# The two last layer norms moved into the experts' loop, and the output written by scatters

## The diff under test

The sorted table's rows grow from 128 to 260 numbers: x, the block's input with the last bias added, a scaled epsilon, the expert's weight, and the number of the output row. They are cleared and filled at the start; padding rows carry a row number that lies out of bounds. All eleven pairs are loaded without waiting for the loop. The loop is written out, and in it each pair also forms the weighted sum, both norms, and two indirect scatters of finished rows into the output. The weighted sum is divided by one plus the token's weight, with epsilon scaled to match, so the routing weights are computed ahead of the slots. ScalarE takes the hidden normalising and the last scaling, and the transposed-x copy; the store, the second table and the gathers are gone. The addition of the bias on GpSimd runs after the first of four roots, not after the last.

```diff
+NPAIR = NS // 2
+NFT, NLD = 4, 2
+RW = 2 * C + 4
+CEPS, CSW, CROW = 2 * C, 2 * C + 1, 2 * C + 2
+NOWHERE = 1 << 20
...
+        XS = arena[:, 0:2 * NPAIR * RW].rearrange("p (m k c) -> p m k c", m=NPAIR, k=2)
...
-            sp.dma_start(xs_d.rearrange("(p n) c -> p (n c)", p=P), VS[:].rearrange("p a b c d -> p (a b c d)")[:, 0:NS * C]).then_inc(s_zf, 16)
+            for half in range(2):
+                sp.dma_start(xs_d[half * NPAIR * P:(half + 1) * NPAIR * P].rearrange("(p n) c -> p (n c)", p=P),
+                             VS[:].rearrange("p a b c d -> p (a b c d)")[:, 0:NPAIR * RW]).then_inc(s_zf, 16)
...
+            sp.dma_start(ROWID[:], consts["rowid"]).then_inc(s_id, 16)
...
+            sp.wait_ge(s_zf, 64)
+            sp.wait_ge(s_zb, 11)
+            sp.dma_start(xs_d.rearrange("(p n) c -> p n c", p=P)[:, :, 2 * C:], FILL[:]).then_inc(s_rf, 16)
...
+            for m in range(NPAIR):
+                if m >= NLD:
+                    sp.wait_ge(s_xs[m % NLD], 16 * (m // NLD))
+                sp.dma_start(XS[:, m], xs_d[2 * m * P:2 * (m + 1) * P].rearrange("(k p) c -> p k c", k=2)).then_inc(s_xs[m % NLD], 16)
...
-            nc.gpsimd.tensor_tensor(XN, XN, ROWS[:, 3, :].unsqueeze(1).broadcast_to([P, NT, C]), ALU.add).then_inc(s_xb, 1)
+                if i == 0:
+                    pool.wait_ge(s_we, 16 * 7)
+                    pool.wait_ge(s_scr[1], 16 * 12)
+                    nc.gpsimd.tensor_tensor(X1B, XN, ROWS[:, 3, :].unsqueeze(1).broadcast_to([P, NT, C]), ALU.add).then_inc(s_xb, 1)
+                    pool.wait_ge(s_id, 16)
+                    nc.gpsimd.tensor_copy(ROWX[:, :, CROW].bitcast(u32), ROWID[:]).then_inc(s_xb, 1)
...
-                nc.gpsimd.indirect_dma_start(xs_d, bass.IndirectOffsetOnAxis(SLOTI[:, n:n + 1], 0), X2[:, n, :], None).then_inc(s_sct, 16)
...
-            def gather(i):
-                for n in range(4 * i, 4 * i + 4):
-                    nc.gpsimd.indirect_dma_start(ACC[:, n, :], None, ys_d, bass.IndirectOffsetOnAxis(SLOTI[:, n:n + 1], 0)).then_inc(s_got[i], 16)
...
+                nc.gpsimd.indirect_dma_start(xs_d, bass.IndirectOffsetOnAxis(SLOTI[:, n:n + 1], 0), ROWX[:, n, :], None).then_inc(s_sct, 16)
+
+            def hidden_and_block_rstd(i):
+                u = i % 2
+                if i + 1 < NPAIR:
+                    pool.wait_ge(s_mvx, i + 2)
+                if i >= 2:
+                    pool.wait_ge(s_mv4, i - 1)
+                k = slice(0 if i + 1 < NPAIR else 2, 4 if i >= 2 else 2)
+                nc.gpsimd.tensor_scalar(VEX[:, u, k], MVX[:, u, k, 1], EPS, None, ALU.add).then_inc(s_vex, 1)
+                pool.wait_ge(s_vex, i + 2)
+                nc.gpsimd.tensor_tensor(RSX[:, u, k], VEX[:, u, k], NH[:, k], ALU.pow).then_inc(s_rsx, 1)
+
+            def sum_rstd(m):
+                pool.wait_ge(s_mv3, m + 1)
+                nc.gpsimd.tensor_tensor(VE3[:, m % 2], MV3[:, m % 2, :, 1], XS[:, m, :, CEPS], ALU.add).then_inc(s_ve3, 1)
+                pool.wait_ge(s_ve3, m + 1)
+                nc.gpsimd.tensor_tensor(RS3[:, m % 2], VE3[:, m % 2], NH[:, 0:2], ALU.pow).then_inc(s_rs3, 1)
+
+            def scatter_rows(m):
+                pool.wait_ge(s_f4, m + 1)
+                for k in range(2):
+                    nc.gpsimd.indirect_dma_start(out_rows, bass.IndirectOffsetOnAxis(XS[:, m, k, CROW:CROW + 1].bitcast(u32), 0), FT[:, m % NFT, k, :],
+                                                 None, bounds_check=NT * P - 1, oob_is_err=False).then_inc(s_os[m % NFT], 16)
+
+            for i in range(-1, NPAIR + 2):
+                hidden_and_block_rstd(i)
+                if 0 <= i - 1 < NPAIR:
+                    sum_rstd(i - 1)
+                if 0 <= i - 3 < NPAIR:
+                    scatter_rows(i - 3)
+            scatter_rows(NPAIR - 1)
...
+            x = tile_experts(mybir.EngineType.PE, 0, NS)
+            for m in range(2):
+                turn_x(m)
+            hidden(0)
+            turn_x(2)
+            hidden(1)
+            turn_hidden(0)
+            for i in range(NPAIR):
+                if i + 3 < NPAIR:
+                    turn_x(i + 3)
+                if i + 2 < NPAIR:
+                    hidden(i + 2)
+                output(i)
+                if i + 1 < NPAIR:
+                    turn_hidden(i + 1)
...
+            def hidden_normalise(m):
+                u, i = m % 2, m - 1
+                act.wait_ge(s_nbx, i + 2)
+                if m > 1:
+                    act.wait_ge(s_td, m - 1)
+                for k in range(2):
+                    o = nc.scalar.activation(HN[:, u, k, :], PS[:, u, k * F:(k + 1) * F], ACT.Identity,
+                                             scale=RSX[:, i % 2, k:k + 1], bias=NBX[:, i % 2, k:k + 1])
+                o.then_inc(s_nrm, 1)
...
+            def output_rows(m):
+                i = m + 2
+                act.wait_ge(s_nbx, i + 2)
+                for k in range(2):
+                    f = FT[:, m % NFT, k, :]
+                    o = nc.scalar.activation(f, f, ACT.Identity, scale=RSX[:, i % 2, 2 + k:3 + k], bias=NBX[:, i % 2, 2 + k:3 + k])
+                o.then_inc(s_f4, 1)
+
             nc.scalar.activation(RC[:, 1, 1:2], IDN[:, 0:1], ACT.Gelu)
+            for m in range(3):
+                copy_x(m)
+                if m == 1:
+                    hidden_normalise(0)
             act.wait_ge(s_te, 1)
+            x = tile_experts(mybir.EngineType.Activation, 0, NS)
+            for i in range(NPAIR + 2):
+                if i < NPAIR:
+                    gelu(i)
+                if i + 3 < NPAIR:
+                    copy_x(i + 3)
+                if i + 1 < NPAIR:
+                    hidden_normalise(i + 1)
+                if i >= 2:
+                    output_rows(i - 2)
...
+            link(tt(t8, OH[:, 0:NT], each(1), ALU.mult))
+            link(red(RSC, t8, ALU.add))
+            dve.wait_ge(s_ed, 1)
+            link(nc.vector.tensor_scalar(key1[:], expd[:], 1.0, None, ALU.add))
+            link(nc.vector.reciprocal(key2[:], key1[:]))
+            link(tt(top1[:], expd[:], key2[:], ALU.mult))
+            link(tt(WS[:], top1[:], key2[:], ALU.add))
+            link(nc.vector.tensor_scalar(diff[:], WS[:], 1.0, None, ALU.add))
+            link(nc.vector.reciprocal(QV[:], diff[:]))
+            link(tt(top1[:], RSC[:], WS[:], ALU.mult))
+            dve.wait_ge(s_scr[1], 16 * 12)
+            tt(ROWX[:, :, CSW], top1[:], QV[:], ALU.mult)
+            stt(ROWX[:, :, CEPS], QV[:], EPS, QV[:], ALU.mult, ALU.mult)
...
+            count = [0]
+
+            def taken(ins):
+                count[0] += 1
+                ins.then_inc(s_st2, 1)
+                dve.wait_ge(s_st2, count[0])
+
+            def hidden_statistics(m):
+                u = (m - 1) % 2
                 dve.wait_ge(s_h1, m + 1)
+                if m > 1:
+                    dve.wait_ge(s_vex, m - 1)
                 for k in range(2):
+                    o = nc.vector.bn_stats(ST2[:, m % 2, k, :], PS[:, m % 2, k * F:(k + 1) * F])
+                taken(o)
                 for k in range(2):
+                    o = nc.vector.bn_aggr(MVX[:, u, k, :], ST2[:, m % 2, k, :])
+                o.then_inc(s_mvx, 1)
+
+            def weighted_sum(m):
+                dve.wait_ge(s_y, m + 1)
+                dve.wait_ge(s_xs[m % NLD], 16 * (m // NLD + 1))
+                if m >= NFT:
+                    dve.wait_ge(s_os[m % NFT], 32 * (m // NFT))
                 for k in range(2):
+                    o = stt(FT[:, m % NFT, k, :], PS[:, 6 + m % 2, k * C:(k + 1) * C], XS[:, m, k, CSW:CSW + 1], XS[:, m, k, 0:C], ALU.mult, ALU.add)
+                o.then_inc(s_f1, 1)
+                dve.wait_ge(s_f1, m + 1)
+                for k in range(2):
+                    o = nc.vector.bn_stats(ST3[:, k, :], FT[:, m % NFT, k, :])
+                taken(o)
+                for k in range(2):
+                    o = nc.vector.bn_aggr(MV3[:, m % 2, k, :], ST3[:, k, :])
+                o.then_inc(s_mv3, 1)
+
+            def shifts(i):
+                u = i % 2
+                k = slice(0 if i + 1 < NPAIR else 2, 4 if i >= 2 else 2)
+                dve.wait_ge(s_rsx, i + 2)
+                stt(NBX[:, u, k], MVX[:, u, k, 0], -1.0, RSX[:, u, k], ALU.mult, ALU.mult).then_inc(s_nbx, 1)
+
+            def block_sum(m):
+                u = (m + 2) % 2
+                dve.wait_ge(s_mv3, m + 1)
+                for k in range(2):
+                    f = FT[:, m % NFT, k, :]
+                    o = stt(f, f, MV3[:, m % 2, k, 0:1], ROWS[:, 2, :], ALU.subtract, ALU.mult)
+                o.then_inc(s_f2, 1)
+                dve.wait_ge(s_rs3, m + 1)
+                dve.wait_ge(s_f2, 2 * m + 1)
+                for k in range(2):
+                    f = FT[:, m % NFT, k, :]
+                    o = stt(f, f, RS3[:, m % 2, k:k + 1], XS[:, m, k, C:2 * C], ALU.mult, ALU.add)
+                o.then_inc(s_f2, 1)
+                dve.wait_ge(s_f2, 2 * m + 2)
+                for k in range(2):
```

(257 more changed lines are left out.)

7 lines of the change are left out of this document (removed).

## What the kernel has to compute

```python
x = layernorm(src + attn) * n1_g + n1_b
top_v, top_i = top_k(x @ moe_gate_w + moe_gate_b, 2)
wts = softmax(top_v); chosen = max(top_i)             # one expert per token
h = gelu(ln(x @ w1[chosen] + b1) * ln_g + ln_b)       # 256 hidden columns
sel = (h @ w2[chosen] + b2) * res_scale[chosen] + x
y = layernorm(x + sel * sum(wts)) * n2_g + n2_b       # the first of the last two norms
out = layernorm(src + y)                              # the second
```

## Where the time went without the edit

| what | value |
| --- | --- |
| median of 3 runs (lowest to highest) | 481.58 us (480.77 to 481.95) |
| the profiled execution, its span | 482.26 us, 480.4 us |
| busy: TensorE, VectorE, ScalarE, GpSimd | 373.1, 280.6, 190.2, 118.2 us |
| first slots written, first scatter issued | 366.25 us, 366.73 us |
| first load of sorted rows issued; first transpose | 388.35 us; 390.41 us |
| from the transposes at 403.29 to those at 425.10, six pairs | 21.81 us |
| eight linked steps on VectorE that weigh the routing | 367.09 to 369.20 us, 0.17 to 0.29 us each |
| last rows of output ready, end of the span | 477.56 us, 480.4 us |

### Its profile

How to read it: one execution, slowest core, us unless ns; L and a number is a source line. 1 busy time by engine, 2 the same in 40 slices (tenths; PEclk the granted TensorE clock), 3 DMA queues, 4 the chain that set the end, 5 groups by cost and what they waited for, 6 DMA issues and landing times.

```text
span 480.4 us, 9394 instructions
## 1 busy us (share of the span) xinstructions
PE 373.1 (78%) x3261; PEld 271.1 (56%) x3262; DVE 280.6 (58%) x676; ACT 190.2 (40%) x388; POOL 118.2 (25%) x171
## 2 busy tenths in 40 slices
PE   6999999999999997799999999996741048882000
PEld 6799999999999984353444444444630026762000
DVE  0444443344444447579899999936968016650684
ACT  2333333433333324730777777772101004452014
POOL 7810000000000004541111111102233722232784
PEclk9899999999999999899999999998555558997555
DMA  6501111000012500496222223200000121211112
GB/s 177 168 29 29 30 28 28 21 7 28 28 28 77 186 1 0 131 281 252 67 72 71 72 70 70 70 24 1 0 1 16 55 72 33 76 44 48 46 40 76
DMA packets 36711, 30.68 MB, mean 64 GB/s; under 512 B 5510, under 2 KB 32486, under 8 KB 36300
## 3 DMA queue, kind: packets, MB, share of 16 engines
q1 hardware_dynamic: 35660, 28.23, 20.3%
q0 software_dynamic: 1024, 2.10, 1.3%
HBM read 18.05 MB, written 12.27 MB: 63 GB/s over the span
## 4 chain that ended last, share of the span: by engine, by line
PE 68%; DVE 13%; POOL 8%; issue 4%; ACT 3%; DMA 2%; SPq 0%; ACTq 0%; POOLq 0%; DVEq 0%
PE PS L836 8%; PE PS L687 5%; PE PS L907 5%; PE PS L706 5%; PE PS L711 5%; PE PS L673 5%; PE PS L724 4%; PE PS L730 4%; PE PS L820 4%; POOL STK L600 3%; POOL sorted_x L585 3%; DVE NM L1331 2%; PE PS L995 2%; PE PS L848 2%; PE PS L843 2%
## 5 line engine op out<-in xcount | busy, mean ns | idle before, releaser
L1027 ACT ACTIVATE ARENA<-PS 128x512 f32<-128x512 f32 (+1 forms) x96 | 58.0, 604 | 125.7 <-PE PS L687 42.6
L1138 ACT ACTIVATE PT<-PS 128x512 f32<-128x512 f32 x128 | 69.8, 601 | 38.6 <-PE PS L907 38.2
L1331 DVE TENSOR_REDUCE NM<-PS 128x4 f32<-128x1024 f32 x66 | 78.1, 1211 | 4.6 <-PE PS L820 3.6
L836 PE MATMUL PS<-PT,VS 128*32 128x256 f32 x512 | 40.9, 391 | 0.0
L521 POOL TENSOR_SCALAR VE<-MV 128x4 f32<-128x4 f32 x4 | 0.9, 227 | 157.1 <-DVE MV L1274 157.1
L1232 DVE TENSOR_TENSOR ARENA<-PS,IDN 128x512 f32<-128x512 f32 x24 | 16.6, 691 | 38.2 <-PE PS L711 38.2
L1164 ACT ACTIVATE STK<-PS,LNW 128x128 f32<-128x128 f32 x44 | 16.5, 456 | 51.8 <-PE PS L986 51.8
L907 PE MATMUL PS<-STK 51*128 51x256 bf16 x256 | 35.8, 272 | 1.2 <-ACT PT L1138 0.5
L1241 DVE COPY ARENA<-PS 128x512 f32<-128x512 f32 x22 | 15.2, 692 | 26.8 <-PE PS L730 26.8
L1227 DVE TENSOR_TENSOR ARENA<-PS,MASK 128x512 f32<-128x512 f32 x24 | 15.6, 686 | 24.0 <-PE PS L698 24.0
L970 PE MATMUL PS<-IDN,STK 128*128 128x128 f32 x22 | 5.5, 341 | 27.4 <-DMA STK<-sorted_x 26.4
(11 more groups left out here) (205 smaller groups left out, 737.6 us busy)
## 6 DMA issues: line engine op xcount, KB each, us to landing
ARENA<-in_lw SPq DMA_DIRECT2D x12, 321.0 KB
STK<-key_rows SPq DMA_DIRECT2D x18, 192.0 KB, 3.3
STK<-query_rows SPq DMA_DIRECT2D x18, 192.0 KB, 3.7
key_rows<-ARENA SPq DMA_DIRECT2D x6, 384.0 KB, 6.5
query_rows<-ARENA SPq DMA_DIRECT2D x6, 384.0 KB, 6.5
W<-in_w SPq DMA_DIRECT2D x2, 1024.0 KB, 6.3
sorted_x<-VS SPq DMA_DIRECT2D x1, 1408.0 KB, 5.8
STK<-sorted_x SPq DMA_DIRECT2D x11, 128.0 KB, 2.1
```

Source lines behind the costliest of these rows:

```text
L836: last = mm(PS[QW * k:QW * (k + 1), 6, 0:T], VS[:, slot, j % 2, 4 * (j // 2) + k, :], PT[:, (2 * j + k // 2) % 4, k % 2, :], start=j % 2 = ...
L1027: copy = lambda out, in_: nc.scalar.activation(out, in_, ACT.Copy)
L1138: nc.scalar.activation(PT[:, (2 * j + k) % 4], PS[:, 4 + k, :].rearrange("p (h t) -> p h t", h=2), ACT.Exp).then_inc(s_exp, 1)
L1331: nc.vector.tensor_reduce(NM[:, slot, j // 4, :, h:h + 2, j % 2], PS[:, 2 * (j % 2):2 * (j % 2) + 2, :].rearrange("p g (h t) -> p g h t", ...
```

## Expected

The prediction took a serial end of 42.5 us behind the last expert copy as the bound: 42.5 - 20 (loop growth) - 10 (remaining end) gives 12.5 us gained, nothing counted ahead of the loop; 469.5 us, range 461 to 478.

## On the chip

Faster: a run takes 2.8% less time than it did.

The changed kernel takes 467.98 us (466.93 to 468.82, 4 runs) against 481.76 us beside it: a ratio of 0.9716, 95% interval 0.9689 to 0.9744, 13.8 us less. The profiled execution was the fastest of the four, 466.93 us with a span of 465.1 us; the other three spans are 465.5 to 467.0 us.

A forecast was written before the change was run, and what follows sets the result against it.

The forecast's parts named there:

- 42.5 us at the end go, about 10 stay.: Behind the last expert-output copy: gathers and VectorE's wait go; one root, scaling, four scatters and a landing remain, about 10 us.
- Eleven pairs grow by 20 us.: Experts' loop: each pair goes from 3.6 to about 5.4 us, so the loop grows by 11 x 1.8 = 20 us.
- VectorE's share: Each pair of the loop: VectorE's statistics, fused steps, merges and shift take some 5.2 us with the small waits.
- eight merges: Each pair of the loop: eight merges counted within VectorE's some 5.2 us.
- GpSimd's 5.1 us: Each pair of the loop: two roots, two small sums and two scatters of 1.3 us take GpSimd about 5.1 us.
- The earlier addition and the later slots cancel.: Ahead of the loop: earlier GpSimd addition gains up to 4 us; routing steps, wider rows and reads cost it; sum counted nothing.
- routing steps ahead of the slots: Ahead of the loop: eleven linked routing steps of 0.2 to 0.3 us now precede the slots, some 2.5 us.
- The way to slower: Within each pair VectorE and GpSimd wait for each other: pair 7 us, loop grows 37, time about 486; slower 0.07.

## Afterwards

### Why the prediction was right

The forecast was 469.5 us, and 467.98 was measured. The direction and the size were right; one of its reasons was too simple, and terms of its sum were mis-sized in both directions, so part of the agreement is luck.

- **The main cause.** Of the old kernel's span of 480.4 us, 42.5 lay behind the last copy of expert output, and in them two engines were each busy for a long time side by side: GpSimd issued sixteen gathers at about 1.25 us each, and VectorE needed about 23.5 us for both norms. The change takes both off the end at once, and most of its gain comes only then. With the norms alone moved into the loop (store and gathers kept) the kernel took 483.2 us; with the scatters alone in the loop (norms behind it) 477.3; with neither, but all else of the change, 483.0; with both, 468.0. The halves bring nothing and 5.7 us; together they bring 15.0, so over 9 us exist only in the pair.
- **"42.5 us at the end go, about 10 stay."** The last pair's last root begins at 455.54 us, with its small addition, and the span ends at 465.1: 9.6 us, for that root, the scaling, four scatters and the last landing. The prediction took all of the 42.5 us as the gathers' and norms' together, which was right for the sum; it did not say that gathers and norms overlapped, and that each half by itself would be worth little.
- **"Eleven pairs grow by 20 us."** From the first transposes to the end of the pairs it was 47.5 us (390.41 to 437.93) and is 65.8 us (389.72 to 455.54): 18.3 more. A pair takes 5.05 us where 5.4 was forecast, so eleven grow by about 15.5; by subtraction the other 2.8 lie where the longer loop fills and drains, a term that the forecast did not have. That 18.3 comes near 20 is partly luck. VectorE's share was mis-sized: 5.2 us by adding means of single instructions, 4.2 us by the busy time, since neighbours overlap (two steps of 0.344 us each take 0.61). The forecast also named eight merges where the kernel has six; eight, at 0.16 us each, would have made its sum about 5.5. GpSimd's 5.1 us was right: 4.4 busy and 0.67 of small gaps, none above 0.30, so GpSimd sets the pace. The margin is thin: without its scatters a pair still takes 4.88 us, as VectorE and GpSimd then hand statistics and roots to and fro, so 2.2 us of scatters cost only 0.17 us a pair.
- **"The earlier addition and the later slots cancel."** VectorE's four steps went from 5.31 us to 1.14 when GpSimd's addition of 128 x 2,048 no longer ran beside them. In the kernel before, the first of the four took 4.52 us and ended at 353.01 us, just behind the addition (352.87); the other three took 0.34 us each. The Trainium skill, page "SBUF — State Buffer", section "Who interferes with whom", has a VectorE instruction with two SBUF inputs contend with a GpSimd instruction that reads SBUF, and not one with at most one SBUF input outside the two-port modes. The trace agrees: the step that stood still had both inputs in SBUF, and a step of 512 columns with one input in PSUM took 0.68 us beside the same addition. With the addition put back behind the last root the kernel took 470.6 us, so the place is worth 2.6 us, where up to 4 was named. Against it stand 1.6 us more of routing steps ahead of the slots (slots came 8.69 us behind the first routing step, 10.25 now; 2.5 was forecast), 0.6 us to the first scatter and 1.2 us for landing and loading the wider rows. In the profiled executions the first transposes came 0.7 us earlier: nearly cancelled, as forecast.
- **The way to slower** that the prediction named was that VectorE and GpSimd wait for each other until a pair takes 7 us. With 5.05 us a pair it did not come: the weighted sum of one pair runs while a root of another is formed, and over five pairs VectorE stands idle for 0.87 us a pair and GpSimd for 0.67.

In the profiled executions 42.5 - 9.6 - 18.3 + 0.7 make the 15.3 us between the spans of 480.4 and 465.1. The medians differ by 13.8, as the profiled execution of the changed kernel was the fastest of its four and that of the old one, 482.26 us, lay above its others.

Beside these, writing the old loop out alone brought 3.6 us (478.0 against 481.6). Its pair fell from 3.64 to 3.41 us; in the profiled executions 1.7 us came in the loop, 1.1 ahead of it and 1.0 behind it. It is no separate part of the 13.8 us: with neither half in the loop, the written-out rest took 483.0. Which part of that rest takes back the gain of writing out was not run by itself. Against the old kernel written out its profiled span is 4.7 us longer: the first transposes come 1.6 us later, the loop takes 2.6 us more (a pair 3.61 us, with the hidden normalising on ScalarE), and 0.5 lie behind it.

### What to carry to other kernels

Where two engines are both busy through an exposed end, taking the work of one away leaves most of the other's; ask of each what would end last if the rest were gone. Here one half brought nothing, the other 5.7 us, and both 15.0. A scatter that writes finished rows to their place can replace a store, a wait and a gather only if all later work on the row is done in the sorted order, so the arithmetic has to move first even though that alone brings nothing (483.2 us against 483.0). Work added to a loop is priced by the engine with the longest queue in a pair, by busy time per pair and the gaps between, not by a sum of single durations; and beside that queue by the chain of results handed between engines, which without the scatters held a pair at 4.88 us, of which VectorE was busy for 4.2 us and GpSimd for 2.2.

### What was not expected of the hardware

VectorE gained 4.17 us by the earlier addition and the kernel only 2.6. Behind its norm VectorE waits for TensorE's transposes and logits, and the rest lies in that wait. The first routing step, with VectorE's idle time before it: in the changed kernel with the addition put back, in the kernel with neither half in the loop (addition early), and in the changed kernel.

```profile
356.72 0.29 DVE L1473 TENSOR_TENSOR VT<-PS,ER 128x128 f32<-128x128 f32 x1 [3.60 <-PE PS L894]
```

```profile
354.77 0.29 DVE L1481 TENSOR_TENSOR VT<-PS,ER 128x128 f32<-128x128 f32 x1 [5.21 <-PE PS L907]
```

```profile
353.64 0.29 DVE L1473 TENSOR_TENSOR VT<-PS,ER 128x128 f32<-128x128 f32 x1 [3.60 <-PE PS L894]
```

The windows' rows tell what TensorE's clock was ahead of it (us, busy times, granted clock, DMA share, GB/s): first the kernel after, then the one with neither half in the loop.

```profile
340.00:348.00 8.00, 6.08 (x42) 4.49 (x40) 7.82 (x32) 1.92 (x4) 2.38 (x4) 0.92 0.00 0
```

```profile
340.00:348.00 8.00, 6.77 (x31) 6.32 (x31) 7.47 (x28) 1.28 (x2) 2.47 (x4) 0.50 0.00 0
```

At a granted clock of 0.50 (the 1.2 GHz level) TensorE is still a group of transposes and logits behind when VectorE ends its norm early, and the logits end 5.3 us after it. With the addition put back the clock was 0.50 in this window too, but TensorE caught up while VectorE stood still, and the logits ended 3.7 us after the norm. So at 0.50 the earlier place is worth 4.17 - 1.6, about the 2.6 us measured. In the profiled execution of the changed kernel the clock was 0.50 until 341 us, rose after TensorE had been busy for most of the stretch from 338 us on (2.68 us up to 341), and stood at 1.00 (the 2.4 GHz level) from 342 to 348 us; there the logits ended 3.7 us after the norm, and it was the fastest execution of the four. Why the clock rose there is not shown: in the kernel with neither half it stayed at 0.50 although TensorE was busy for 6.77 of the window's 8 us. That the other three executions of the changed kernel ran at the lower clock here is a guess, as only the profiled one has a trace; it fits that their mean clocks over the whole execution were 0.893, 0.890 and 0.890 against 0.907, and that the window stood at 0.50 in the kernel before and in all five experiments.
